# Moving PSUM evictions of an attention stage from ScalarE to VectorE, and an addition of the tail to GpSimd

**Profiler page.** The page is one execution under the profiler, slowest core; times in us unless marked ns, Lnnn a source line. Parts: engine busy times, 40 slices in busy tenths (PEclk is TensorE's granted clock), DMA queues, the critical chain, the costliest instruction groups (busy, mean ns, idle before and its releaser), DMA issues.

```text
span 2633.6 us, 32926 instructions; the slowest of 8 cores (2620.5 to 2633.6 us)
## 1 busy us (share of the span) xinstructions
PE 1758.5 (67%) x8829; PEld 890.0 (34%) x8936; DVE 612.3 (23%) x1264; ACT 563.6 (21%) x1289; POOL 161.3 (6%) x290
## 2 busy tenths in 40 slices
PE   0455555555556556555546989999996999999800
PEld 0333333332223223322443334444442444444400
DVE  3122222222234565445110001001010000000055
ACT  1111111343234665411333111111110000000200
POOL 0111100110000000000000000000000000000022
PEclk9755555666665555578676999999998999999755
DMA  9311111021040000033002654444445345344123
GB/s 217 86 60 61 56 61 58 29 81 48 0 74 1 3 15 1 1 112 128 17 1 49 129 111 73 80 72 80 73 77 100 80 91 110 80 104 96 57 104 136
DMA packets 46792, 185.14 MB, mean 70 GB/s; under 512 B 6560, under 2 KB 10912, under 8 KB 37152
## 3 DMA queue, kind: packets, MB, share of 16 engines
q0 software_dynamic: 27744, 86.02, 19.4%
q1 hardware_dynamic: 18880, 97.00, 10.3%
HBM read 243.86 MB, written 25.17 MB: 102 GB/s over the span
## 4 chain that ended last, share of the span: by engine, by line
PE 59%; issue 13%; ACT 10%; DVE 8%; DMA 4%; POOL 3%; another core or an unknown queue 1%; ACTq 1%; DVEq 1%; POOLq 0%; SPq 0%
PE PSA L981 17%; PE PSA L1014 17%; PE PSA L531 4%; PE PSA L957 3%; PE PSA L440 3%; ACT arena L447 3%; PE PSA L675 3%; PE PSA L550 3%; PE PSA L795 2%; PE PSA L830 2%; PE PSA L774 2%; DVE arena L748 2%; ACT arena L779 2%; DMA arena<-we 1%; PE PSA L879 1%
## 5 line engine op out<-in xcount | busy, mean ns | idle before, releaser
L1014 PE MATMUL PSA<-arena 128*128 128x512 bf16 x2007 | 441.4, 380 | 23.5 <-DMA arena<-wd 21.4
L981 PE MATMUL PSA<-arena 128*128 128x512 bf16 x2007 | 442.9, 380 | 16.1 <-DMA arena<-wu 10.9
L1014 PEld LDWEIGHTS PSA<-arena 128*128 128x128 bf16 x2048 | 200.6, 98 | 264.3 <-issue 23.8
L981 PEld LDWEIGHTS PSA<-arena 128*128 128x128 bf16 x2048 | 200.5, 98 | 258.5 <-issue 19.7
L440 PE MATMUL PSA<-identb,arena 128*128 128x128 bf16 x960 | 122.0, 280 | 175.7 <-ACT arena L447 43.8
L447 ACT CAST arena<-PSA 128x512 bf16<-128x512 f32 x256 | 149.9, 586 | 233.2 <-PE PSA L440 219.4
L989 DVE TENSOR_TENSOR arena<-arena 128x1024 bf16<-128x1024 bf16 x64 | 44.3, 692 | 580.0 <-ACT arena L986 580.0
L774 PE MATMUL PSA<-arena 128*128 128x128 bf16 (+1 forms) x448 | 84.5, 300 | 132.2 <-ACT arena L779 30.4
L440 PEld LDWEIGHTS PSA<-identb,arena 128*128 128x128 bf16 x960 | 76.9, 119 | 217.5 <-issue 212.8
L986 ACT ACTIVATE arena<-PSA 128x1024 bf16<-128x1024 f32 x64 | 65.6, 1024 | 393.7 <-PE PSA L981 393.7
L531 PE MATMUL PSA<-arena 128*128 128x256 bf16 x512 | 112.1, 410 | 43.5 <-DMA arena<-wk 26.7
(11 more groups left out here) (113 smaller groups left out, 1414.9 us busy)
## 6 DMA issues: line engine op xcount, KB each, us to landing
arena<-xb SPq DMA_DIRECT2D x16, 2048.0 KB, 9.3
arena<-wu POOLq DMA_DIRECT2D x64, 512.0 KB, 5.2
arena<-wd POOLq DMA_DIRECT2D x32, 1024.0 KB, 13.0
arena<-xq SPq DMA_DIRECT2D x4, 2048.0 KB, 9.4
arena<-xq SPq DMA_DIRECT2D x8, 1024.0 KB, 6.8
x1sp<-arena SPq DMA_DIRECT2D x8, 1024.0 KB, 4.8
arena<-we POOLq DMA_DIRECT2D x16, 512.0 KB, 6.8
moesp<-arena SPq DMA_DIRECT2D x16, 512.0 KB, 7.1
```

Source lines behind the costliest of these rows:

```text
L981: items = [(lambda e, k=k, seg=seg, sl=sl, pb=pb: e.matmul(pv(512 * pb, 512), wub[sl].rearrange("p (k c) -> p k c", k=KD)[:, k, :], xn2Tv[ ...
L1014: items.append(lambda e, kp=kp, wsl=wsl, seg=seg, pb=pb: e.matmul(pv(512 * pb, 512), wdb[wsl].rearrange("p (k c) -> p k c", k=32)[:, kp % ...
```

**Starting point.**

- median of 3 runs: 2639.17 us (2635.76 to 2844.2)
- the profiled execution: its own time, and its span: 2635.14 us, 2633.6 us
- busy share of the span: PE 67%, VectorE 23%, ScalarE 21%, GpSimd 6%
- granted TensorE clock in the attention stage (762 to 1125 us): 0.50
- VectorE and ScalarE busy, 762 to 873 us (1088 keys): 54.79 and 56.50 of 111 us
- VectorE and ScalarE busy, 873 to 990 us (64 keys, mostly): 70.86 and 75.79 of 117 us
- VectorE, ScalarE, GpSimd busy, 2490 to 2634 us (tail): 71.13, 12.91, 35.94 of 144 us
- times gamma in the tail, L1083, GpSimd, 128x2048 f32 x8: mean 4492 ns

**Computes.**

```python
x = x + attn(layernorm(x))
#   q, k: 32 semantic + 32 rotary dims per head, 16 heads, 4 KV heads, v: 64 dims
#   keys: first 3072 positions mean-pooled by 64 (48 keys), then 1024 local keys
scores = jnp.where(mask, scores * exp(logit_scale), NEG_INF)
probs  = jax.nn.softmax(scores, axis=-1)
out    = einsum('bhqk,bhkd->bhqd', probs, v2) @ Wo
x = x + ffn(layernorm(x))
#   y = relu(h @ up_w)**2 @ down_w + (h @ expert_weight) * (sum of top-2 gate logits)
#   ffn = layernorm(y) * ln_gamma + ln_beta
```

**Change tried.** The copy of the transposed probabilities goes to VectorE for heads of 512 keys or fewer and stays on ScalarE for wider ones. The copy of the product with V goes to VectorE for all heads. In the tail, the addition of the residual goes from VectorE to GpSimd.

```diff
+                evac_eng = 'scalar' if w > 512 else 'vector'
                 for k0 in range(0, len(kts), 4):
                     ...
                     MMG(items, [f'Pb{hp}', f'diag{hp}'], ['bank6'])
-                    E('scalar', lambda e, k0=k0, kn=kn, pq=pq: e.copy(
-                        out=PTs[pq][:, 128 * k0:128 * (k0 + kn)], in_=pv(6 * 512, 128 * kn)),
-                      reads=['bank6'], writes=[f'PTs{pq}'])
+                    if evac_eng == 'scalar':
+                        E('scalar', lambda e, k0=k0, kn=kn, pq=pq: e.copy(
+                            out=PTs[pq][:, 128 * k0:128 * (k0 + kn)], in_=pv(6 * 512, 128 * kn)),
+                          reads=['bank6'], writes=[f'PTs{pq}'])
+                    else:
+                        E('vector', lambda e, k0=k0, kn=kn, pq=pq: e.tensor_copy(
+                            PTs[pq][:, 128 * k0:128 * (k0 + kn)], pv(6 * 512, 128 * kn)),
+                          reads=['bank6'], writes=[f'PTs{pq}'])
...
                 MMG(items, ['V2', f'PTs{pq}'], ['bank7'])
-                E('scalar', lambda e, m=m, half=half, j=j: e.copy(
-                    out=OTv[64 * half:64 * (half + 1), m, 128 * j:128 * (j + 1)],
-                    in_=pv(7 * 512, 128, 0, 64)),
+                E('vector', lambda e, m=m, half=half, j=j: e.tensor_copy(
+                    OTv[64 * half:64 * (half + 1), m, 128 * j:128 * (j + 1)],
+                    pv(7 * 512, 128, 0, 64)),
                   reads=['bank7'], writes=['OT'])
...
-                E('vector', lambda e, tt=tt, sl=sl: e.tensor_tensor(
+                E('gpsimd', lambda e, tt=tt, sl=sl: e.tensor_tensor(
                     out=outt[sl], in0=ytv[:, tt, :], in1=x1r[sl], op=ALU.add),
                   reads=['ytok', f'x1r{sl}'], writes=[f'outt{sl}'])
```

**Outcome.** Run time went up by 8.3%.

The changed kernel takes 2855.61 us (median) beside 2635.92 us for the kernel before, measured again with it: ratio 1.0826, 95% interval 1.081 to 1.0842, slower by 8.3%. Four of the changed kernel's ten executions and three of the other's ten lay higher, up to 2952.01 and 2844.2 us, with a lower granted clock on one or both dies; the medians are of all ten, ratio and interval of the undisturbed ones. The profiled execution spans 2847.5 us (before: 2633.6). The granted TensorE clock in the attention stage is 0.50 in both.

A forecast was written before the change was run, and what follows sets the result against it. The prediction took program-order queues to close one serial loop per head through VectorE and TensorE. From 2639 us, it added 248 in the attention and took off 16 in the tail: 2871 us, range 2825 to 2915.

The forecast's parts named there:

- Wide heads: In the 32 heads of 1088 keys, one serial loop of 9.1 us per head, 3.2 more each, +102 us.
- Narrow heads: In the 80 heads of 64 keys, VectorE idles for the AV product, then evicts: +1.36 us each, +109 us.
- 576-key heads: The 16 heads of 576 keys lie half way between wide and narrow: about 2.3 us each, +37 us.
- The copy of the transposed block: In the narrow heads, its eviction on VectorE fits inside the wait for the AV product.
- Tail: Residual add leaves VectorE's chain, hiding under GpSimd's next-tile statistics seven times; the last runs at 4.49 us: about -16 us.
- The other side: In attention, VectorE's lead keeps the loop from closing; evictions free, only the tail counts: about 2623 us; within 2% given 0.04.

**Why the prediction was right.**

The forecast was 2871 us, in a range of 2825 to 2915, from 2639; the kernel takes 2855.61, against 2635.92 for the kernel before measured beside it.

**The main cause.** The copy of the product with V (64x128, 0.28 us) was moved from ScalarE's queue into VectorE's, behind the diagonal matrix of the next head and ahead of the row minimum of the one after. That product stands on TensorE behind the transposes that need that same diagonal. VectorE therefore could not start the next minimum until transposes and product were done, and TensorE could not start the next transposes until minimum, negation and diagonal were done: the head became one serial loop, 8.97 us for a head of 1088 keys where it was 5.94. That copy moved by itself, with nothing else changed, took 2862.54 us against 2632.06; the same copies on the same engine, placed one step later in its queue, took 2644.84 us. So some 218 of the 230 us are order, not work. The rest of the change adds little to the attention beside that copy (232.5 us in all, 227.1 with the copy alone), although the copy of the transposed block closes a loop of its own in the narrow heads when it stands alone: with the product's copy back on ScalarE the kernel took 2697.25 us.

**It is a loop through two queues.** With the copy left exactly where the change puts it, and only the product with V emitted ahead of the transposes on TensorE, the kernel took 2656.15 us. Cutting either edge restores the pace of the wide heads (5.93 us). In the 80 heads of 64 keys a part of the loss stays, 11.6 us with the copy one step later and 19.9 us with the product earlier, less than the 22.6 us that the 80 copies last. The rule that VectorE and ScalarE run their queues strictly in order is stated by the Trainium skill, "TensorE: Matmul & The Clock Gate", section "Architectural detail: the array is 16× 32×32, not 1× 128×128"; the trace agrees: in the changed kernel VectorE stood still 5.38 us ahead of a 0.28 us copy while the next minimum waited behind it, whose scores TensorE had begun at 800.43 and computed in 1.08 us, some 8 us before the minimum started at 809.96.

**The sizes.** The forecast counted three terms in the attention and one in the tail.

- Wide heads: forecast 9.1 us each and +102 us; measured 8.97 us and +95.2 us (45.5 and 49.7 in the two blocks). The loop was summed from durations and gaps of the old timeline (3.29 + 0.25 + 5.39 + 0.2); after, it was 3.27 + 0.26 + 5.41 + 0.03. Only the way back from the copy to the minimum was too long in the forecast. And not all 32 heads pay: the first block grew by less than the last, because VectorE's lead carries its first two heads (2.63 and 3.20 us, beside 2.64 and 3.19 before).
- Narrow heads: forecast +1.36 us each, +109 us; measured +98.7 us, 1.23 each. This term was a little mis-sized: I took VectorE to be busy nearly without a break and added the whole stretch from the diagonal's end to the copy's end to every head. VectorE was busy only 68.21 of 119.98 us there. What runs nearly without a break is its chain from minimum to end of diagonal, 1.21 us of a head's 1.35, before and after. Behind it there was already a gap of about 0.14 us (907.45 to 907.58 in the old timeline, for one), which the new stretch of 1.39 and 0.04 us back replaces: +1.29 us a head in the steady run and not 1.36. The rest of the difference lies at the start of the stage, where the first three heads took 12.55 us before and 13.08 after, and so hardly paid.
- 576-key heads: forecast +37 us by halving between the other two; measured +38.7. No row of such a head stood behind this term. That it came out so close is in part luck.
- The copy of the transposed block was said to hide inside the wait of the other one. Measured: 2.7 us for all 80. Only beside the other one is it free, however: with the product's copy back on ScalarE the narrow stage was still 75.0 us longer than before (195.0 against 120.0), so each of the two moves was enough to close a loop there.
- Tail: forecast -16 us; measured -14.1 (131.3 to 117.2). A tile's chain fell from about 15.84 to 13.50 us, 2.3 and not the 2.6 that was counted: the next tile's statistics, which on VectorE had begun just before the addition's end (2565.56, the end being at 2565.64), now start 0.17 us after the addition of beta. GpSimd's addition is hidden with nothing to spare: it ends at 2761.61, and the next tile's scaling, which waits for it because both use the buffer name ytok, starts at 2761.78. It costs nothing yet: VectorE stands still 1.04 us ahead of that scaling in both kernels.

**The other side.** The forecast named as its strongest way to be wrong that VectorE's lead is so deep that the loop never closes, with 2623 us. It did not hold: the lead was used up after two wide heads, and from then on VectorE stood still about 5.4 us ahead of each copy. What decides is whether the chain of waits leads back to the same step or to an earlier one. With the copy one step later it leads back to an earlier one, and the kernel lost only 0.5%.

**What the load alone costs.** With the loop open, 128 copies on VectorE cost 12.8 us with the copy one step later (2644.84 against 2632.06), of which 11.6 in the narrow heads, and 24.1 us with the product earlier, of which 19.9 there. Relieving ScalarE gained next to nothing: the wide stages took 87.5 and 84.6 us with the copy one step later, against 87.9 and 84.9.

The Trainium skill, "TensorEngine Tiling (Array Packing)", section "PSUM Bottleneck", advises to use both ScalarE and VectorE for PSUM evacuation. In this kernel it brings no gain for the product's copy in any of the three orders: the time was 1.0876 of the old one in the place that the change gives it, 1.0049 one step later, and 1.0092 with the product earlier. Neither engine was full in the first wide stage (VectorE and ScalarE 46.23 and 42.74 us busy of 87.88), which is the likely reason.

**What to carry to other kernels.**

Before an eviction is moved to another engine, write down both queues for one step of the pipeline: what stands ahead of the eviction there, what stands behind it, and what the producer of its input waits for. If that producer waits, through any engine, for something of the same step that the new engine has just made, the move turns a pipeline into a loop, and the price is the loop's whole length less the old period, not the length of the copy. That length can be summed from the old timeline, and the cure is to emit the eviction one step later or its producer one place earlier. The cure opens the loop; it does not make the copy free where the new engine has little slack (here 11.6 and 19.9 us in the 80 short heads).

**What the runs showed of the hardware.**

- The copy of 64x128 fp32 from PSUM to bf16 took 283 ns on VectorE and 258 ns on ScalarE; that of 128x128 took 292 and 266 ns. On both engines doubling the partitions cost about 8 to 9 ns.
- GpSimd's addition of two 128x2048 fp32 operands took 4500 ns while VectorE computed statistics beside it, and GpSimd's product of the same shape with VectorE idle took 4492 ns; VectorE's statistics took 694 ns beside it and 692 before. The two did not slow one another. The Trainium skill, "SBUF — State Buffer", section "🔬 SBUF: two separate sides", says that VectorE and GpSimd exclude one another on a shared port when VectorE runs in a two-port mode, or reads two SBUF inputs while GpSimd reads SBUF; the statistics read one input, and the trace agrees that such a pair runs side by side. In the traces before and after, no instruction of GpSimd overlaps one of VectorE with two SBUF inputs, so that half of the rule is not tested here.
